# One tile less a chunk picked by TensorE, one more gathered by GpSimd, in layer 0 of a graph network

**Trace summary.** The page is one execution under the profiler, slowest core; times in us unless marked ns, Lnnn a source line. Parts: engine busy times, 40 slices in busy tenths (PEclk is TensorE's granted clock), DMA queues, the critical chain, the costliest instruction groups (busy, mean ns, idle before and its releaser), DMA issues.

```text
span 3254.9 us, 55308 instructions
## 1 busy us (share of the span) xinstructions
PE 2652.9 (82%) x15988; PEld 2126.3 (65%) x15988; DVE 2676.6 (82%) x5685; ACT 1331.1 (41%) x2362; POOL 2203.0 (68%) x2261
## 2 busy tenths in 40 slices
PE   5608999999999605999999997888729798988881
PEld 5606888788888505989889895555416565656661
DVE  8955999999999739989899996888828888888883
ACT  0003666566666303666667664555402121212220
POOL 0166777777777267878887873666447777777774
PEclk7656999999999857999999998999959999999996
DMA  3031111111111122211111112444312122111211
GB/s 122 9 113 22 22 23 23 36 23 39 23 39 20 35 76 63 31 31 27 31 27 31 27 27 57 118 122 121 96 33 40 43 47 50 39 48 39 52 32 25
DMA packets 151788, 152.91 MB, mean 47 GB/s; under 512 B 61615, under 2 KB 133749, under 8 KB 148524
## 3 DMA queue, kind: packets, MB, share of 16 engines
q1 hardware_dynamic: 86380, 129.30, 13.2%
q0 software_dynamic: 65344, 22.96, 6.9%
HBM read 122.09 MB, written 30.02 MB: 47 GB/s over the span
## 4 chain that ended last, share of the span: by engine, by line
PE 36%; DVE 20%; POOL 19%; issue 16%; DMA 6%; ACT 1%; DVEq 1%; POOLq 0%; ACTq 0%; SPq 0%
POOL gat L689 14%; PE p_ends L2031 14%; PE p_pair L2111 6%; DMA gat<-table,istage 5%; PE p_pair L2233 5%; PE p_pair L2099 3%; PE p_ends L2124 3%; DVE prod L1573 2%; POOL last_rows L748 2%; DVE wide L1633 2%; DVE stat_m L1197 2%; POOL starts L738 2%; PE p_ends L2233 2%; DVE wide L1644 2%; PE p_e L2132 1%
## 5 line engine op out<-in xcount | busy, mean ns | idle before, releaser
L689 POOL DMA_INDIRECT gat<-table,istage x1700 | 1799.0, 1058 | 553.7 <-issue 451.7
L2031 PE MATMUL p_ends<-onehot,stat_m 128*112 128x448 bf16 x4000 | 942.4, 388 | 20.7 <-DVE onehot L1179 10.2
L2031 PEld LDWEIGHTS p_ends<-onehot,stat_m 128*112 128x112 bf16 (+1 forms) x4000 | 871.4, 305 | 69.9 <-issue 53.1
L1179 DVE TENSOR_SCALAR onehot<-iota_lo,lstage 128x448 bf16<-128x448 f16 x1000 | 327.3, 340 | 30.7 <-PE p_ends L2031 30.5
L883 ACT ACTIVATE hid<-p_pair,b1c 128x512 f32<-128x512 f32 x200 | 126.5, 684 | 499.8 <-PE p_pair L2376 499.8
L689 POOL DMA_INDIRECT gat<-table2f,istage x200 | 206.9, 1035 | 132.8 <-ACT wide L1011 77.8
L819 ACT ACTIVATE ea<-iota_lo,lstage 128x448 f16<-128x448 f16 x200 | 122.1, 658 | 297.2 <-PE p_ends L2031 232.2
L2111 PEld LDWEIGHTS p_pair<-w,hid 128*128 128x128 f32 x1600 | 204.0, 200 | 40.4 <-issue 39.4
L2233 PE MATMUL p_pair<-stat_m,tabs 112*112 112x512 f16 x800 | 195.5, 388 | 26.2 <-ACT stat_m L1005 22.0
L2398 PE MATMUL p_pair<-w2t,hid 128*128 128x256 f32 x800 | 208.0, 405 | 9.9 <-DVEq L1928 9.7
L789 ACT ACTIVATE hid<-p_pair,b1c 128x512 f32<-128x512 f32 x200 | 126.6, 684 | 205.3 <-PE p_pair L2099 205.3
(11 more groups left out here) (343 smaller groups left out, 5197.9 us busy)
## 6 DMA issues: line engine op xcount, KB each, us to landing
onehot<-digits_t SPq DMA_DIRECT2D x100, 336.0 KB, 4.1
gat<-table,istage POOLq DMA_INDIRECT x1700, 2.4
running<-wide SPq DMA_DIRECT2D x15, 1280.0 KB, 4.6
stat_m<-starts SPq DMA_DIRECT2D x10, 1600.0 KB, 6.6
stat_m<-digits_t SPq DMA_DIRECT2D x50, 238.0 KB
onehot<-digits_t SPq DMA_DIRECT2D x50, 224.0 KB, 4.1
packed<-digits_t SPq DMA_DIRECT2D x25, 336.0 KB
stat_m<-digits_t SPq DMA_DIRECT2D x25, 336.0 KB, 4.4
```

The costliest lines, as they stand in the source:

```text
L689: pool.indirect_dma_start(row(s, t, d), None, table, bass.IndirectOffsetOnAxis(istage[:, s, d, t:t + 1], 0)).then_inc(landed[s], 16)
L1179: row = v.tensor_scalar(onehot_row(4, g, 0, k), iota_lo[0:EP, :], lstage[:, s, 0, t:t + 1], None, ALU.is_equal)
L2031: last = te.matmul(acc, masks[:, s, q, :, g * og + k], onehot_row(ring, g, d, k), start=False, stop=False, skip_group_check=True)
```

**Starting point.**

- median of 3 runs: 3264.67 us
- lowest, highest: 3256.74, 3264.72 us
- profiled execution: time, span: 3256.74 us, 3254.9 us
- busy PE, DVE, ACT, POOL: 82%, 82%, 41%, 68% of the span
- mean granted clock of TensorE: 0.895 of full speed
- layer 0's chunks: from about 256 to about 1080 us of the span
- in 600 to 800 us: PE, DVE, ACT, POOL busy: 197.49, 190.28, 122.38, 157.49 us

**Computes.**

```python
src, dst = (edge_index[0], edge_index[1])
xs, xd = (x[src], x[dst])
def reflection(a, b):
    h = jax.nn.relu(jnp.concatenate([a, b], axis=1) @ W1.T + b1)
    return h @ W2.T + b2
F_s = householder(reflection(xs, xd))
F_d = householder(reflection(xd, xs))
L_sd = -jnp.einsum('eki,ekj->eij', F_s, F_d)
coef = deg_inv_sqrt[src] * deg_inv_sqrt[dst]
msg_s = coef[:, None] * jnp.einsum('eij,ej->ei', L_sd, xd)
msg_d = coef[:, None] * jnp.einsum('eji,ej->ei', L_sd, xs)
out = x - jnp.zeros_like(x).at[src].add(msg_s) - jnp.zeros_like(x).at[dst].add(msg_d)
return jax.nn.relu(out)
```

**Patch.** In layer 0 `PT[0]` goes from 4 to 3, so GpSimd gathers 13 tiles of each chunk and TensorE picks 3; the digits loaded, the one-hot columns, the mask and the folds shrink with it. The masked product moves from the end of `stat_m` to `part_b`, which layer 0 does not use, and the folded rows move from bank `p_e` to columns of bank `p_pick` behind the picked ones. The third hidden product now writes `p_e` and the fourth `p_a`, and the wait ahead of the third asks for one read hidden bank instead of two.

```diff
-PT = {0: 4, 1: 6, 2: 12, 3: 4}
+PT = {0: 3, 1: 6, 2: 12, 3: 4}
...
-        p_hid0 = [p_a, p_b, p_a, p_b]
+        p_hid0 = [p_a, p_b, p_e, p_a]
...
-        half_f = stat_m.shape[2] * stat_m.shape[3] * CT // 2
-        masked0 = (dig_p.bitcast(F32).rearrange("p (s w) -> p s w", s=2)
-                   [0:HR, :, half_f - PT[0] // 2 * EP:half_f])
+        masked0 = part_b[:, :, :, :].rearrange("p q c t -> p (q c t)").bitcast(F32)[0:HR, 0:PT[0] * EP]
         p_picked0 = p_pick[0:HR, 0:PT[0] * EP]
-        p_folded0 = p_e[0:EP, 0:PT[0] * CR]
+        p_folded0 = p_pick[0:EP, PT[0] * EP:PT[0] * (EP + CR)]
...
-                    high, product = (t.rearrange("p (k w) -> p k w", k=2) for t in (lob[0][:, s, 1, :], p_picked0))
-                    v.scalar_tensor_tensor(masked0, high, high_r[:, 0:1], product,
+                    v.scalar_tensor_tensor(masked0, lob[0][:, s, 1, :], high_r[:, 0:1], p_picked0,
                                            ALU.is_equal, ALU.mult).then_inc(s_masked[0], 1)
...
                     if j == 2:
-                        pe.wait_ge(s_hs[0], i2 * 4 + 2)
+                        pe.wait_ge(s_hs[0], i2 * 4 + 1)
...
                 for k in range(PT[0]):
-                    last = te.matmul(p_folded0[:, k * CR:(k + 1) * CR], masked0[:, k // 2, k % 2 * EP:(k % 2 + 1) * EP],
+                    last = te.matmul(p_folded0[:, k * CR:(k + 1) * CR], masked0[:, k * EP:(k + 1) * EP],
                                      fold_r[:, :], start=True, stop=True)
```

**Effect.** The kernel now needs 0.65% more time.

The changed kernel takes 3283.06 us in the median (3281.40 to 3287.59, four runs) against 3264.34 us before: 18.7 us slower, ratio 1.0065 with a 95% interval of 1.0047 to 1.0084.

The account below looks back on a forecast made before the run. TensorE and GpSimd were both taken as full in layer 0; 48 extra gathers at 1.24 us make 60 us, less 6.0 us of waits and about 10 us of lead, leaving 44 us of loss: 3308 us, range 3284 to 3324.

Parts of the forecast that it names:

- the low end: Low end of the range, 3284 us: reached if shorter VectorE work unstretches GpSimd's gathers.
- TensorE's saving: TensorE, layer 0: a quarter of pick and folds goes, 0.65 us a chunk, 33 us in fifty.
- that GpSimd was already as full as TensorE: GpSimd, layer 0: index stagings 16.61 us apart, only 6.0 us of waits in 780 us, so as full as TensorE.
- 60 us for the extra gathers: GpSimd, layer 0: one more gather in each of 48 chunks at 1.24 us, 60 us, lengthening not growing.
- Idle time on TensorE: TensorE, layer 0: with GpSimd's chunk at about 17.8 us, TensorE's saving of 33 us becomes idle time.
- The upper end of the range: 3324 us: reached if the gathers' lead is smaller and TensorE's clock suffers from the gaps.
- The lead of the gathers: Layer 0: gathered rows land well before they are packed; using up that lead once takes about 10 us off the loss.
- The strongest way to the other side: Layer 0: GpSimd's long gathers only follow the others, the thirteenth fits in, about 3232 us; chance of faster 0.08.
- The new bank for the third hidden product: Layer 0: frees nothing that waits, since a scatter group stands between the second and third hidden products; no size given.

**Why the prediction was wrong.**

The prediction said: slower, 3308 us, 3284 to 3324. The kernel is slower, at 3283.06 us: the direction and the engine were right, and the 44 us of loss were more than twice the 18.7 us measured. The measured time lies just under the low end, and the reason given for that end, that lighter VectorE work would shorten the gathers, names part of what happened: they did become shorter.

**The main cause of the outcome is the thirteenth gather a chunk on GpSimd in layer 0.** The same changed kernel without it, with 12 gathers a chunk and one tile's rows left out, took 3228.46 us, 36 us less than before; with it 3283.06 us, 54.6 us more. The other way round, the kernel before with nothing but an extra gather took 3303.69 us, 39 us more. The change is thus a gain of 36 us from the lighter TensorE and VectorE and a loss of 55 us on GpSimd. The two are not independent: with the extra gather already in, the same lighter work gave only 20.6 us.

**TensorE's saving was sized right.** The forecast took a quarter of pick and folds, 0.65 us a chunk and 33 us in all. The trace after shows the pick at 1.30 us (1.73 before) and the folds at 0.66 (0.88), and in the changed kernel with only 12 gathers the gain was 36 us, 26 to 43 us by its interval.

**The step that failed first: that GpSimd was already as full as TensorE.** The forecast read this from its gathers standing one behind the other with only 0.30 us of issue, 16.6 us a chunk, and only 6.0 us of waits in 780. But those gathers averaged 1.07 us where the least is 0.94, and the surplus, 1.57 us a chunk, is not a fixed need. When TensorE and VectorE became lighter and the gathers stayed 12, GpSimd's chunk fell from 16.78 to 16.39 us in the mean (16.60 to 16.11 in the median) with only a little more waiting (11.9 us), and the surplus to 1.14 us. TensorE set the pace in both kernels: of 600 us it was busy 595.1 before and 595.5 with the lighter work. Whether the surplus fell because GpSimd had only been following, or because lighter VectorE work met the gathers less, is not told apart.

**The mis-sized term: 60 us for the extra gathers.** The forecast priced an extra gather at 0.94 + 0.30 = 1.24 us, took the lengthening as unchanged by the change, and subtracted 6 us of waits: 54 us. The last gather of layer 0 ends 1096.7 - 1061.7 = 35 us later. The mean chunk of GpSimd grew by 0.79 us, 16.78 to 17.57, since the lengthening fell from 1.57 to 1.20 us; over 50 chunks these 0.37 us are 18 us, about the missing amount of 54 - 35 = 19 us. In the kernel before with only the extra gather, the lengthening stayed at 1.58 us and the last gather came 59.9 us later: there the forecast's price holds. The forecast had the shorter gathers only as the reason for its low end and put them at nothing in its sum; they were worth 18 us.

**Why the lengthening moves.** For the most part a gather is lengthened when one of VectorE's long 16-bit products (message part times mask, 1792 elements a partition, 1.05 us) starts late in it or in the gap behind it. In the kernel before, the gathers that a product touches are 0.96 us longer in the mean where it starts 1.2 to 1.4 us after the start of the gather before it, and 0.02 us where it starts 0.2 to 0.4 us after it. With one of the two products a chunk cut to a seventh, the lengthening fell from 1.20 to 0.73 us and the kernel from 3283.06 to 3256.00 us. The change left these products as long as they were, but they fell at better moments. In 400 to 1050 us, before, 31 of 79 started 1.2 us or more after a gather's start, and after the change 10 of 74. A product cost the gathers that it touched 0.57 us in the mean before and 0.42 us after. Why they fell so is not shown, and a quarter of the surplus, before and after, is in gathers that no such product touched.

The page "SBUF — State Buffer" of the Trainium skill says under "Who interferes with whom" that a VectorE instruction with two SBUF inputs contends with a GpSimd instruction that reads SBUF, and that the order of issue decides which of them waits. The trace agrees on the side of the gathers, which read their indices from SBUF: a gather that met a product took 2.00 us, and the one behind it 0.94 us. The same section infers that a product of two tensors leaves the making of a transfer's descriptors alone; by the measurement it does lengthen these gathers. That it is the port was not tested apart.

Narrowing VectorE's columns and mask alone, with the extra gather, cut the lengthening from 1.58 to 1.32 us and gave about 7 us; lightening TensorE alone gave about 9 us and left the lengthening at 1.53. Neither gain is clear of the noise, and how the 20.6 us of the whole divide between the two is not settled.

**Idle time on TensorE, said to swallow its saving: half right.** TensorE now waits for the packed rows in 16 of 45 chunks, 31.8 us in all, and before there was no such wait. But its saving was not lost whole, since with the extra gather in both kernels the lighter work still gave 20.6 us. Some waits also cost clock. At each of the three longest, 4.3 to 4.4 us, the granted clock fell to 0.50 (1.2 GHz) for 10 to 20 us: in the stretch from 612.7 to 623.0 us a pick takes 2.56 instead of 1.30 us. At the other thirteen, up to 2.4 us long, it stayed at 1.00. Two more falls, of 6.8 us each, came at waits of 2.1 and 2.3 us for VectorE's one-hot columns. In 400 to 1000 us the mean is 0.95 against 1.00 before. The upper end of the range had allowed for this.

**The lead of the gathers: right.** The forecast let about 10 us of delay be absorbed because rows landed early. From the last gather's end to the read of the last rows of layer 0's sums it was 53.8 us before and is 43.5 us after, 10.3 us less.

**The strongest way to the other side did not come.** It was that GpSimd only follows the others, so that the thirteenth gather fits in and the time is 3232 us. The gathers did become shorter, but the thirteenth does not fit; the changed kernel came near that time only with twelve, at 3228.46 us.

**The new bank for the third hidden product was said to free nothing.** No run changed it alone. With 12 gathers the gain was 36 us where pick and folds account for 33, and its interval is 26 to 43 us, so no effect shows, and one of up to some 10 us is not excluded.

**What to carry to other kernels.**

A row of instructions without gaps does not show that an engine is full: compare each duration with the least of its kind, ask what lies under the surplus, and do not take it for fixed when the other engines' work is changed. Where two engines are within some per cent of each other, neither the gain nor the price of moving work between them is one number. Here the lighter side gained 36 us without the extra gather and 21 us with it, and the gather cost 39 us in the kernel before and 55 us in the changed one. A first test of such a change is to put only the added work into the kernel before, and in another kernel to take only the removed work out.

**What the runs showed of the hardware.**

A gather that GpSimd issues by indirect DMA takes between 0.94 and 2.00 us. Most of the surplus, 45 of 60 us in the kernel before, is in gathers that a 1.05 us product of two 16-bit SBUF tensors on VectorE touches. Such a product costs 0.02 us if it starts 0.2 to 0.4 us after a gather's start, and 0.96 us if it starts at 1.2 to 1.4 us, when the next gather is about to begin.

A wait of TensorE of 4.3 us (610.5 to 614.8 us), in an otherwise full stretch, went with 10.3 us at a granted clock of 0.50 (1.2 GHz), from 612.7 to 623.0 us, in which transposes and pick took 3.7 us instead of 1.75.
